# Perceiver kernel, cross-attention: five P\*V runs a batch in place of seven, and the second half of the keys behind tile 10's scores

## Chip, cores and metric

One Trainium2 chip, one core of it. The metric is the device time of one execution in microseconds (us).

## The reference

One layer of cross-attention, self-attention and a small mixture of experts, all in f32, over 16 batches of 64 tokens by 128 features. The change lies in the cross-attention alone: 64 queries a batch attend to 1601 context rows, 16 heads of 8 features.

```
q, k, v = heads(layernorm(x)), heads(ctx), heads(ctx)     # 16 heads of 8
scores = einsum('bhqd,bhkd->bhqk', q, k) / sqrt(8)
scores = where(mask > 0, scores, -10000)                  # mask 16 x 64 x 1601, int32
attn = softmax(scores)
x = x + (einsum('bhqk,bhkd->bhqd', attn, v) merged) @ Wo + bo
```

## The kernel before

The cross-attention goes over the 16 batches one after the other. The keys of a batch are cut into 13 tiles of 128 rows (the last has 65). Every engine has its own program, written out in full, and semaphores tie them together; nothing is scheduled by a tool. The engines' work on a batch b in the main loop (TensorE L780 to L822, ScalarE L564 to L574, VectorE L984 to L1008):

- **Scores** (`scores`, L683): one tile of scores, four matmuls of 256 columns on L669, into one of two wide PSUM banks. The inputs hold no masked place, so the branch without marks is the one that runs. `exp` (L480) turns it into probabilities on ScalarE (L487), which frees the bank.
- **P\*V** (`pv`, L694): the probabilities of one tile times the values, in matmuls 32 output columns wide (L702), the profile shows 16 a tile. They stand in runs: before, tiles 11 and 12 of the batch before; 0 and 1; 2 and 3; 4 and 5; 6 and 7; 8; 9 and 10, seven runs.
- **Fills** (`fill`, L639): a first pass over the scores of batch b + 1, which only finds the largest score of each row. A fill is a matmul of 512 columns on L653 into one of three PSUM banks, 24 a batch, and 2 more that hold four narrow ones each. VectorE's `unit` (L889, L898) reads each and takes the maximum. A fill waits until the unit three before it has run (L648, L649). `FILL_PLAN` (L65) says how many fills stand at each of four places of a round i = 0 to 5 (a round has the scores of tiles 2i and 2i + 1): behind the first scores, behind the P\*V run, behind the second scores, and behind the step.
- **Steps** (`STEPS`, L68): the context of batch b + 2 is turned (T, L615), projected to keys (K, L626) and to values (V, L636), in two halves, and V's second half for batch b + 1. They use the two wide banks too, in turn with the scores, in the order of `wide_uses` (L80): use n waits until use n - 2 has been read. Keys are read twice: `key_hi` on ScalarE (L460), then `key_lo` on VectorE (L879), which frees the bank. T and V are copied out by ScalarE (L446, L473).
- **Row maxima**: when the last unit has run, `find_max` (L903) on VectorE forms the negated maxima, TensorE turns them (`max_rows`, L657, L661, L662), `copy_max` (L922) copies them, and SyncE sends them to the query stack (L294). The first scores of batch b + 1 wait for that (L685).
- **GpSimd** makes the marks of masked places from the mask (L375), copies half of them for the scores (L382), and spreads the queries over the head rows (L366). ScalarE sums the marks (L491).
- **SyncE** issues the DMAs in the order L334 to L346: keys of half 1 to the key stack (L277), context, mask, keys of half 0, the row of maxima (L294).

`exp` of a tile waits for the P\*V of the tile three before it, since `probs` has three buffers (L485).

Of the kernel before, what the change touches and what calls it, by code (L numbers as in the profile page):

```python
# [36 lines left out]
P = 128  # L37
# [27 lines left out]
FILL_PLAN = [(2, 2, 0, 2), (1, 2, 0, 3), (2, 1, 0, 1), (2, 0, 0, 3), (2, 1, 2, 0), (0, 0, 0, 0)]  # L65
# [14 lines left out]
def wide_uses():  # L80
# [16 lines left out]
def cross_attention(nc, io, keep):  # L97
# [6 lines left out]
    with ExitStack() as ctx:  # L104
# [12 lines left out]
        probs = sb("probs", [P, 3, 1024])  # L117
# [3 lines left out]
        a1 = [sb(f"mark_pass1_{i}", [P, SK], BF16) for i in range(2)]  # L121
        a2 = [sb(f"mark_pass2_{i}", [SQ, SK], BF16) for i in range(2)]
# [53 lines left out]
        mark2_ready = sem("mark2_ready")  # L176
# [178 lines left out]
        def _(pool):  # L355
# [14 lines left out]
            def marks(b):  # L370

                if b >= 2:
                    pool.wait_ge(unit_done, FILLS * (b - 1))
                pool.wait_ge(mask_landed, 32 * (b + 1))
                pool.tensor_scalar(a1[b % 2][:, :], mraw[:, :], 0, MARK, ALU.is_le, ALU.mult).then_inc(mark_ready, 1)  # L375
# [15 lines left out]
            marks2(0)  # L391
# [12 lines left out]
            for b in range(B - 2):  # L404
# [7 lines left out]
                marks2(b + 2)  # L412
# [18 lines left out]
        def _(act):  # L431
# [48 lines left out]
            def exp(b, t):  # L480
# [83 lines left out]
            for b in range(B):  # L564
                for i in range(6):
                    exp(b, 2 * i)
                    exp(b, 2 * i + 1)
# [6 lines left out]
                    step(b, i)  # L574
# [3 lines left out]
        def _(pe):  # L578
# [95 lines left out]
            def mark_scores(b, t):  # L674
# [19 lines left out]
            def pv(b, t):  # L694
# [85 lines left out]
            for b in range(B):  # L780
                pe.wait_ge(negmax_copied, b + 1)
                pe.wait_ge(mark2_ready, b + 1)
# [8 lines left out]
                for i in range(6):  # L791
# [28 lines left out]
            pv(B - 1, NT - 2)  # L820
            pv(B - 1, NT - 1)
# [3 lines left out]
        def _(dve):  # L825
# [63 lines left out]
            def unit(b, f):  # L889
# [4 lines left out]
                for i, k in enumerate(fill_units(f)):  # L894
# [4 lines left out]
                                                        in1=a1[b % 2][:, 512 * c:512 * c + w], scale=1.0, scalar=-3.0e38, op0=ALU.add, op1=ALU.max,  # L899
# [71 lines left out]
            nc.vector.tensor_scalar(a1[0][:, :], mraw[:, :], 0, MARK, ALU.is_le, ALU.mult).then_inc(mark_ready, 1)  # L971
# [949 lines left out]
```

## Time and profile before

| | us |
|---|---|
| median of 3 runs | 694.76 |
| lowest and highest run | 693.8, 699.2 |
| the profiled execution | 695.93 |
| its span in the trace | 693.9 |

The profile is of one execution. Its span is what the trace covers; the execution's own time is 2.0 us more. Times inside it count from the start of the span. Engines are PE (TensorE matmul), PEld (its weight loads), DVE (VectorE), ACT (ScalarE), POOL (GpSimd) and SP (SyncE). The starts of matmuls are recorded, their ends are modelled and overlap the next, so distances on TensorE are taken from start to start. "[0.41 <-DVE keys_lo L879]" behind a row is idle time just before it and what ended it.

### The profile page before, as it was taken

The page shows a single profiled execution, that of the slowest core. Times are in us where ns is not written, and L with a number is a line of the kernel's source. Part 1 is how long each engine was busy: PE and PEld are TensorE (multiplying, and loading weights), DVE is VectorE, ACT ScalarE, POOL GpSimd, SP SyncE. Part 2 cuts the span into 40 slices and gives each one's busy share as a digit, 9 for nine tenths or more (in the row PEclk, how much of TensorE's full clock was granted, in tenths as well). Part 3 has the DMA queues.
Part 4 walks back from the last instruction along what each step waited for, and adds up shares of the span by engine and source line. Part 5 has one row for each costly group of instructions (what it writes and reads, how often), then busy time and mean ns, then how long its engine had stood idle before and what let it go on. Part 6 is the DMA issues. An engine that isn't in the chain of part 4 may idle for free. (4 is left out here: it accounts for less than half of the span.)

```text
span 693.9 us, 17212 instructions
## 1 busy us (share of the span) xinstructions
PE 644.2 (93%) x6566; PEld 502.8 (72%) x6566; DVE 402.3 (58%) x1498; ACT 409.7 (59%) x568; POOL 234.6 (34%) x209
## 2 busy tenths in 40 slices
PE   7889899999999999999999999999997888999997
PEld 4556677776777777677777767777665576889997
DVE  6575576757567675756767575576815674411212
ACT  3557666575766657576665757666564865353350
POOL 6356525333352533335253333542052240011110
PEclk9899999999999999999999999999999999999999
DMA  7966455656645564764555566535502000010111
GB/s 163 226 134 148 112 130 136 156 139 143 150 113 129 136 146 113 176 152 108 134 136 143 146 141 148 117 88 132 151 7 64 1 1 16 16 46 31 34 41 31
DMA packets 61539, 75.21 MB, mean 108 GB/s; under 512 B 9448, under 2 KB 45536, under 8 KB 61440
## 3 DMA queue, kind: packets, MB, share of 16 engines
q1 hardware_dynamic: 59074, 72.09, 43.5%
q10 hardware_dynamic: 2366, 1.71, 1.1%
q8 instruction: 74, 1.21, 0.8%
q14 instruction: 25, 0.20, 0.1%
HBM read 33.59 MB, written 0.52 MB: 49 GB/s over the span
## 5 line engine op out<-in xcount | busy, mean ns | idle before, releaser
L898 DVE CUSTOM_DVE_ANT_0 masked_scores_junk<-scores_rows,mark_pass 128x512 bf16<-128x512 f32 (+1 forms) x512 | 266.9, 572 | 152.0 <-PE scores_rows L653 150.4
L487 ACT ACTIVATE probs<-wide 128x1024 f32<-128x1024 f32 (+1 forms) x208 | 212.3, 1023 | 147.5 <-PE wide L669 145.0
L653 PE MATMUL scores_rows<-key_stack,q_pass 96*128 96x512 f32 (+1 forms) x512 | 163.8, 406 | 4.7 <-DVE chunk_max L898 2.7
L669 PE MATMUL wide<-q_pass,key_stack 98*128 98x256 f32 (+1 forms) x832 | 140.4, 294 | 18.7 <-DVE keys_lo L879 14.4
L669 PEld LDWEIGHTS wide<-q_pass,key_stack 98*128 98x128 f32 (+1 forms) x832 | 115.7, 185 | 48.7 <-issue 43.6
L375 POOL TENSOR_SCALAR mark_pass<-mask_raw 128x1601 bf16<-128x1601 int32 x15 | 84.3, 5621 | 185.0 <-DMA mask_raw<-in_mask_BxSxS_if 146.0
L702 PE MATMUL out_acc<-probs,values 128*32 128x128 f32 (+1 forms) x3328 | 115.2, 276 | 0.7 <-issue 0.3
L366 POOL TENSOR_TENSOR q_pass<-q_roles,constants 96x256 fp32r<-96x256 f32 x128 | 75.2, 616 | 91.3 <-PE wide L669 85.0
L702 PEld LDWEIGHTS out_acc<-probs,values 128*32 128x32 f32 (+1 forms) x3328 | 84.1, 109 | 29.7 <-issue 25.5
L653 PEld LDWEIGHTS scores_rows<-key_stack,q_pass 96*128 96x128 f32 x512 | 80.6, 191 | 32.1 <-DVE chunk_max L898 18.3
L1597 ACT ACTIVATE hidden<-moe_bank,b_cols 128x512 f32<-128x512 f32 x64 | 41.3, 689 | 49.9 <-PE moe_bank L1645 48.7
L1733 DVE SCALAR_TENSOR_TENSOR x_tokens<-moe_bank,gates,x_tokens 128x128 f32<-128x128 f32 x64 | 18.0, 345 | 71.9 <-PE moe_bank L1656 71.9
L1656 PEld LDWEIGHTS moe_bank<-w,hidden 128*128 128x128 f32 x512 | 58.2, 192 | 0.5
L1656 PE MATMUL moe_bank<-w,hidden 128*128 128x128 f32 x512 | 58.3, 275 | 0.0
L626 PE MATMUL wide<-context_T,w_k 128*128 128x512 f32 (+1 forms) x128 | 53.6, 544 | 4.6 <-ACT context_T L446 4.6
L636 PE MATMUL wide<-w_v,context_T 128*128 128x128 f32 (+1 forms) x416 | 54.9, 284 | 0.2 <-DVE keys_lo L879 0.2
L636 PEld LDWEIGHTS wide<-w_v,context_T 128*128 128x128 f32 (+1 forms) x416 | 49.9, 193 | 3.4 <-issue 2.8
L460 ACT ACTIVATE keys_hi<-wide,b_k 128x512 fp32r<-128x512 f32 (+1 forms) x48 | 33.8, 706 | 24.1 <-PE wide L626 22.6
L898 DVE DVE_READ_ACCUMULATOR2_ANT chunk_max<- 128x1 f32 x512 | 42.7, 83 | 0.0
L626 PEld LDWEIGHTS wide<-context_T,w_k 128*128 128x128 f32 x128 | 23.6, 203 | 22.2 <-issue 17.0
L879 DVE SCALAR_TENSOR_TENSOR keys_lo<-wide,b_k,keys_hi 128x512 fp32r<-128x512 f32 (+1 forms) x48 | 35.7, 770 | 3.6 <-ACT keys_hi L460 2.6
L446 ACT ACTIVATE context_T<-wide 128x1024 f32<-128x1024 f32 (+1 forms) x32 | 26.7, 833 | 8.2 <-PE wide L615 5.7
(222 smaller groups left out, 589.6 us busy)
## 6 DMA issues: line engine op xcount, KB each, us to landing
key_stack<-keys_hi SPq DMA_DIRECT2D x120, 128.0 KB, 2.4
mask_raw<-in_mask_BxSxS_if SPq DMA_DIRECT2D x32, 400.2 KB, 6.3
key_stack<-keys_hi SPq DMA_DIRECT2D x124, 72.1 KB, 2.1
context<-in_ctx SPq DMA_DIRECT2D x15, 512.0 KB, 4.6
key_stack<-keys_lo SPq DMA_DIRECT2D x60, 128.0 KB, 2.4
key_stack<-keys_lo SPq DMA_DIRECT2D x64, 72.1 KB, 2.1
w<-in_L_ffn_w SPq DMA_DIRECT2D x16, 256.0 KB, 3.0
context<-in_ctx SPq DMA_DIRECT2D x15, 256.0 KB
```

The lines of the kernel that those rows point to most:

```text
L366: op = pool.tensor_tensor(out[:, :, h, :], qr[0:KS, :, b * SQ:(b + 1) * SQ], bd[:, h:h + 1].unsqueeze(1).to_broadcast([KS, NG, SQ]), ALU.mult)
L375: pool.tensor_scalar(a1[b % 2][:, :], mraw[:, :], 0, MARK, ALU.is_le, ALU.mult).then_inc(mark_ready, 1)
L487: nc.scalar.activation(probs[0:r, n % 3, :], bank(use)[0:r, :], ACT.Exp).then_inc(read_of(use), 1)
L626: last = nc.tensor.matmul(bank(use)[:, a - lo:z - lo], wk[:, :], ctxT[:, a:z], start=True, stop=True)
L636: last = nc.tensor.matmul(bank(use)[0:r, P * j:P * j + P], ctxT[:, P * t:P * t + r], wv[:, :], start=True, stop=True)
L653: last = nc.tensor.matmul(s1[n % 3][:, w * i:w * i + w], q1[b % 2][0:KS, P * j:P * j + P], kst[b % 2][0:KS, j // 2, 512 * c:512 * c + w], ...
L669: last = nc.tensor.matmul(s2[0:r, 256 * g:256 * g + 256], kst[b % 2][p0:p1, g, P * t:P * t + r], q2[b % 2][p0:p1, 256 * g:256 * g + 256], ...
L702: last = nc.tensor.matmul(po[32 * c:32 * c + 32, P * half:P * half + P], vx[0:r, b % 2, t, 32 * j:32 * j + 32], probs[0:r, (NT * b + t) % ...
L879: op = nc.vector.scalar_tensor_tensor(out=st_lo[:, lo:hi], in0=bank(use)[:, at:at + hi - lo], scalar=bk[:, 0:1], in1=st_hi[:, lo:hi].bitca ...
L898: op = nc.vector.tensor_tensor_reduce(out=sjunk[:, n % 3, at:at + w], in0=s1[n % 3][:, at:at + w], in1=a1[b % 2][:, 512 * c:512 * c + w], ...
L1597: nc.scalar.activation(hT[:, par, c, 512 * th:512 * th + 512], ps[(k + 2) % 4][:, :], ACT.Relu, bias=col).then_inc(h_copied, 1)
L1656: last = nc.tensor.matmul(ps[6 + g][:, P * (n % 4):P * (n % 4) + P], hT[:, par, c, P * n:P * n + P], w2[:, par, c, :], start=(c == 0), sto ...
```

## The change

- P\*V of a batch stands in five runs: tiles 10, 11 and 12 of the batch before in round 0; none in round 1; tiles 0, 1 and 2 in round 2; 3, 4 and 5 in round 3; 6 and 7 in round 4; 8 and 9 in round 5. `probs` has four buffers, and `exp` waits for the P\*V of the tile four before.
- `FILL_PLAN` moves one fill from round 0 and one from round 2 to round 1. Rounds 0 to 2 have 5, 8 and 3 fills in place of 6, 6 and 4.
- The second half of the keys of batch b + 2 (step 4) is computed behind tile 10's scores instead of behind tile 9's, and `wide_uses` and ScalarE's order follow. VectorE's order is left but for the place of the fills.
- The marks have three buffers, and the scores read them directly: GpSimd's copy (L382) and its semaphore are gone.

```
-FILL_PLAN = [(2, 2, 0, 2), (1, 2, 0, 3), (2, 1, 0, 1), (2, 0, 0, 3), (2, 1, 2, 0), (0, 0, 0, 0)]
+FILL_PLAN = [(1, 2, 0, 2), (2, 3, 0, 3), (2, 0, 0, 1), (2, 0, 0, 3), (2, 1, 2, 0), (0, 0, 0, 0)]
+PV_PLAN = [(), (), (0, 1, 2), (3, 4, 5), (6, 7), (8, 9)]
...
         for i in range(6):
-            uses += [("tile", b, 2 * i), ("tile", b, 2 * i + 1)]
+            uses.append(("tile", b, 2 * i))
+            if i == 5 and b + 2 < B:
+                uses.append(("K", b + 2, 1))
+            uses.append(("tile", b, 2 * i + 1))
...
-            if b + ahead < B:
+            if b + ahead < B and i != 4:
...
-        probs = sb("probs", [P, 3, 1024])
+        probs = sb("probs", [P, 4, 1024])
...
-        a1 = [sb(f"mark_pass1_{i}", [P, SK], BF16) for i in range(2)]
-        a2 = [sb(f"mark_pass2_{i}", [SQ, SK], BF16) for i in range(2)]
+        marks3 = [sb(f"marks_{i}", [P, SK], BF16) for i in range(3)]
...
             def marks(b):
 
-                if b >= 2:
-                    pool.wait_ge(unit_done, FILLS * (b - 1))
+                if b >= 3:
+                    pool.wait_ge(unit_done, FILLS * (b - 2))
+                    await_filled(pool, ("tile", b - 3, NT - 1))
...
-            def marks2(b):
-
-                if b >= 2:
-                    await_filled(pool, ("tile", b - 2, NT - 1))
-                pool.wait_ge(mark_ready, b + 1)
-                pool.tensor_copy(a2[b % 2][:, :], a1[b % 2][0:SQ, :]).then_inc(mark2_ready, 1)
...
-                if n >= 3:
-                    act.wait_ge(pv_done, n - 2)
+                if n >= 4:
+                    act.wait_ge(pv_done, n - 3)
...
                     exp(b, 2 * i)
+                    if i == 5:
+                        step(b, 4)
                     exp(b, 2 * i + 1)
...
-                    step(b, i)
+                    if i != 4:
+                        step(b, i)
...
                     if i == 0 and b > 0:
-                        pv(b - 1, NT - 2)
-                        pv(b - 1, NT - 1)
-                    if i > 0:
-                        pv(b, 2 * i - 2)
-                    if 0 < i < 5:
-                        pv(b, 2 * i - 1)
+                        for t in range(NT - 3, NT):
+                            pv(b - 1, t)
+                    if i == 5:
+                        step(b, 4)
+                    for t in PV_PLAN[i]:
+                        pv(b, t)
...
                     if i == 5:
                         scores(b, NT - 1, masked)
-                        pv(b, NT - 4)
-                        pv(b, NT - 3)
-                    step(b, i)
+                    if i != 4:
+                        step(b, i)
```

How it moves the order. In these rows a score group shows as its branches (with marks, then without): the four `wide<-q_pass` matmuls behind an UNCONDITIONAL_BRANCH are those that run. `scores_rows` are fills, `out_acc` is P\*V (8 to a tile here), and lines of the changed kernel are a few lower. First TensorE in round 1 of one batch, from the fills behind V through tile 2's scores, before:

```order
L653 MATMUL scores_rows<-key_stack,q_pass_1 128x512 x2
L687 COMPARE_AND_BRANCH
L669 MATMUL wide<-q_pass_0,key_stack 128x256 x4
L680 MATMUL wide<-mark_rhs,mark_pass_0 128x512 x6
L669 MATMUL wide<-q_pass_0,key_stack 128x256 x4
L687 UNCONDITIONAL_BRANCH
L669 MATMUL wide<-q_pass_0,key_stack 128x256 x4
L691 UNCONDITIONAL_BRANCH
L653 MATMUL scores_rows<-key_stack,q_pass_1 128x512
L702 MATMUL out_acc<-probs,values 32x128 x16
L653 MATMUL scores_rows<-key_stack,q_pass_1 128x512 x2
```

The same place of the changed kernel:

```order
L648 MATMUL scores_rows<-key_stack,q_pass_1 128x512 x2
L682 COMPARE_AND_BRANCH
L664 MATMUL wide<-q_pass_0,key_stack 128x256 x4
L675 MATMUL wide<-mark_rhs,marks 128x512 x6
L664 MATMUL wide<-q_pass_0,key_stack 128x256 x4
L682 UNCONDITIONAL_BRANCH
L664 MATMUL wide<-q_pass_0,key_stack 128x256 x4
L686 UNCONDITIONAL_BRANCH
L648 MATMUL scores_rows<-key_stack,q_pass_1 128x512 x5
```

One fill, a run of two tiles and two fills have become five fills in a row. Next TensorE between tile 9's narrow fills and the transposes of the maxima, before; K is the `w_k` pair, and tile 10's scores stand between it and the run:

```order
L626 MATMUL wide<-context_T,w_k 128x512
L626 MATMUL wide<-context_T,w_k 128x65
L687 COMPARE_AND_BRANCH
L669 MATMUL wide<-q_pass_0,key_stack 128x256 x4
L680 MATMUL wide<-mark_rhs,mark_pass_0 128x512 x6
L669 MATMUL wide<-q_pass_0,key_stack 128x256 x4
L687 UNCONDITIONAL_BRANCH
L669 MATMUL wide<-q_pass_0,key_stack 128x256 x4
L691 UNCONDITIONAL_BRANCH
L702 MATMUL out_acc<-probs,values 32x128 x8
L661 MATMUL scores_rows<-constants,neg_max_hi_lo 16x128
```

The changed kernel, from the branch of tile 10's scores that runs:

```order
L664 MATMUL wide<-q_pass_0,key_stack 128x256 x4
L686 UNCONDITIONAL_BRANCH
L621 MATMUL wide<-context_T,w_k 128x512
L621 MATMUL wide<-context_T,w_k 128x65
L697 MATMUL out_acc<-probs,values 32x128 x16
L656 MATMUL scores_rows<-constants,neg_max_hi_lo 16x128
```

K now follows tile 10's scores, and tile 9's P\*V has joined tile 8's. Last, the end of the batch on TensorE, from tile 12's scores to V (`w_v`), before:

```order
L687 UNCONDITIONAL_BRANCH
L669 MATMUL wide<-q_pass_0,key_stack 65x256 x4
L691 UNCONDITIONAL_BRANCH
L702 MATMUL out_acc<-probs,values 32x128 x16
L636 MATMUL wide<-w_v,context_T 128x128 x8
```

And in the changed kernel:

```order
L682 UNCONDITIONAL_BRANCH
L664 MATMUL wide<-q_pass_0,key_stack 65x256 x4
L686 UNCONDITIONAL_BRANCH
L631 MATMUL wide<-w_v,context_T 128x128 x8
L778 TENSOR_LOAD any_masked
```

V stands directly behind tile 12's scores.

## Rows read from the trace of the kernel before

**Rows 1.** Window: busy PE, PEld, DVE, ACT, POOL; granted clock, DMA share, GB/s.

```profile
267.62:297.92 30.30, 29.08 (x345) 22.42 (x344) 20.30 (x76) 19.76 (x24) 11.70 (x11) 1.00 0.59 138
```

**Rows 2.** TensorE's timeline of that batch: start, duration, line, work, count.

```profile
271.83 0.71 PE L653 MATMUL scores_rows<-key_stack,q_pass 96*128 96x512 f32 x2
272.38 0.68 PE L669 MATMUL wide<-q_pass,key_stack 98*128 98x256 f32 x4
272.90 0.40 PE L653 MATMUL scores_rows<-key_stack,q_pass 96*128 96x512 f32 x1
273.23 1.08 PE L702 MATMUL out_acc<-probs,values 128*32 128x128 f32 x32
274.24 0.73 PE L653 MATMUL scores_rows<-key_stack,q_pass 96*128 96x512 f32 x2
274.81 0.64 PE L669 MATMUL wide<-q_pass,key_stack 98*128 98x256 f32 x4
...
276.85 0.70 PE L669 MATMUL wide<-q_pass,key_stack 98*128 98x256 f32 x4
...
278.38 1.08 PE L702 MATMUL out_acc<-probs,values 128*32 128x128 f32 x32
...
280.20 1.88 PE L626 MATMUL wide<-context_T,w_k 128*128 128x512 f32 x4
...
284.69 0.74 PE L669 MATMUL wide<-q_pass,key_stack 98*128 98x256 f32 x4 [0.41 <-DVE keys_lo L879]
...
286.79 0.74 PE L669 MATMUL wide<-q_pass,key_stack 98*128 98x256 f32 x4
...
289.39 0.64 PE L669 MATMUL wide<-q_pass,key_stack 98*128 98x256 f32 x4
...
290.68 1.27 PE L626 MATMUL wide<-context_T,w_k 128*128 128x512 f32 x4
...
292.41 0.65 PE L702 MATMUL out_acc<-probs,values 128*32 128x128 f32 x16
292.99 0.28 PE L661 MATMUL scores_rows<-constants,neg_max_hi_lo 128*16 128x128 f32 x1
...
293.95 1.22 PE L669 MATMUL wide<-q_pass,key_stack 98*128 98x256 f32 x8 [0.57 <-DVE keys_lo L879]
...
296.11 2.05 PE L636 MATMUL wide<-w_v,context_T 128*128 128x128 f32 x16
297.92 0.37 PE L669 MATMUL wide<-q_pass,key_stack 98*128 98x256 f32 x1
```

**Rows 3.** TensorE's timeline: the second fill behind tile 4, a lone fill between scores.

```profile
277.96 0.49 PE L653 MATMUL scores_rows<-key_stack,q_pass 96*128 96x512 f32 x1
...
492.49 0.40 PE L653 MATMUL scores_rows<-key_stack,q_pass 96*128 96x512 f32 x1
492.72 0.64 PE L669 MATMUL wide<-q_pass,key_stack 98*128 98x256 f32 x4
```

**Rows 4.** VectorE's timeline: units of the same batch.

```profile
272.34 0.69 DVE L898 CUSTOM_DVE_ANT_0 masked_scores_junk<-scores_rows,mark_pass 128x512 bf16<-128x512 f32 x1 [0.74 <-PE scores_rows L653]
...
277.20 0.69 DVE L898 CUSTOM_DVE_ANT_0 masked_scores_junk<-scores_rows,mark_pass 128x512 bf16<-128x512 f32 x1
...
277.82 0.69 DVE L898 CUSTOM_DVE_ANT_0 masked_scores_junk<-scores_rows,mark_pass 128x512 bf16<-128x512 f32 x1
```

**Rows 5.** ScalarE's timeline: the exp of tile 7, and keys_hi of half 1.

```profile
285.46 1.02 ACT L487 ACTIVATE probs<-wide 128x1024 f32<-128x1024 f32 x1 [1.60 <-PE wide L669]
...
292.05 0.74 ACT L460 ACTIVATE keys_hi<-wide,b_k 128x577 fp32r<-128x577 f32 x1 [0.96 <-PE wide L626]
```

**Rows 6.** Groups of instructions by line and shape: GpSimd's copy of the marks.

```profile
L382 POOL COPY mark_pass<-mark_pass 64x1601 bf16<-64x1601 bf16 x16 | 24.3, 1516 | 0.0
```

**Rows 7.** Timeline of batch 14's end: the row's DMA issue, the next first scores.

```profile
503.49 0.68 SPq L294 DMA_DIRECT2D q_pass<-neg_max_rows  x1
...
505.73 0.50 PE L669 MATMUL wide<-q_pass,key_stack 98*128 98x256 f32 x2 [0.51 <-DMA q_pass<-neg_max_rows]
```

More of the change, by code:

```diff
@@ L370, in marks @@
             def marks(b):
[L372 to L373 removed]
+                if b >= 3:
+                    pool.wait_ge(unit_done, FILLS * (b - 2))
+                    await_filled(pool, ("tile", b - 3, NT - 1))
                 pool.wait_ge(mask_landed, 32 * (b + 1))
[L375 to L382 removed]
+                pool.tensor_scalar(marks3[b % 3][:, :], mraw[:, :], 0, MARK, ALU.is_le, ALU.mult).then_inc(mark_ready, 1)
             def query_lo(g):
@@ L390, in _ @@
             spread(q1[0], 0, q1_ready)
-            marks2(0)
             spread(q2[0], 0, q2_ready)
@@ L484, in exp @@
                 await_filled(act, use)
-                if n >= 3:
-                    act.wait_ge(pv_done, n - 2)
-                nc.scalar.activation(probs[0:r, n % 3, :], bank(use)[0:r, :], ACT.Exp).then_inc(read_of(use), 1)
+                if n >= 4:
+                    act.wait_ge(pv_done, n - 3)
+                nc.scalar.activation(probs[0:r, n % 4, :], bank(use)[0:r, :], ACT.Exp).then_inc(read_of(use), 1)
             def mark_sum(b):
                 act.wait_ge(mark_ready, b + 1)
-                nc.scalar.activation(ajunk[:, :], a1[b % 2][:, :], ACT.Identity, accum_out=asum[:, b % 2:b % 2 + 1]).then_inc(marksum_ready, 1)
+                nc.scalar.activation(ajunk[:, :], marks3[b % 3][:, :], ACT.Identity, accum_out=asum[:, b % 2:b % 2 + 1]).then_inc(marksum_ready, 1)
             def query_hi(part):
@@ L679, in mark_scores @@
                     for n in range(2):
-                        nc.tensor.matmul(s2[0:r, 512 * n:512 * n + 512], a2[b % 2][:, P * t:P * t + r],
+                        nc.tensor.matmul(s2[0:r, 512 * n:512 * n + 512], marks3[b % 3][0:SQ, P * t:P * t + r],
                                          mrhs[:, f, :, :].rearrange("p h q -> p (h q)"), start=False, stop=True, skip_group_check=True)
@@ L702, in pv @@
                     last = nc.tensor.matmul(po[32 * c:32 * c + 32, P * half:P * half + P], vx[0:r, b % 2, t, 32 * j:32 * j + 32],
-                                            probs[0:r, (NT * b + t) % 3, P * j:P * j + P], start=(t == 0 and half == 0), stop=(t == NT - 1), skip_group_check=True)
+                                            probs[0:r, (NT * b + t) % 4, P * j:P * j + P], start=(t == 0 and half == 0), stop=(t == NT - 1), skip_group_check=True)
                 last.then_inc(pv_done, 1)
@@ L781, in _ @@
                 pe.wait_ge(negmax_copied, b + 1)
-                pe.wait_ge(mark2_ready, b + 1)
+                pe.wait_ge(mark_ready, b + 1)
                 masked = pe.value_load(flag[0:1, b % 2:b % 2 + 1], min_val=0, max_val=1)
@@ L819, in _ @@
                         flip_bias()
-            pv(B - 1, NT - 2)
-            pv(B - 1, NT - 1)
+            for t in range(NT - 3, NT):
+                pv(B - 1, t)
         @block.vector
@@ L898, in unit @@
                     op = nc.vector.tensor_tensor_reduce(out=sjunk[:, n % 3, at:at + w], in0=s1[n % 3][:, at:at + w],
-                                                        in1=a1[b % 2][:, 512 * c:512 * c + w], scale=1.0, scalar=-3.0e38, op0=ALU.add, op1=ALU.max,
+                                                        in1=marks3[b % 3][:, 512 * c:512 * c + w], scale=1.0, scalar=-3.0e38, op0=ALU.add, op1=ALU.max,
                                                         accum_out=mx[:, b % 2, j, c:c + 1])
@@ L970, in _ @@
             dve.wait_ge(mask_landed, 32)
-            nc.vector.tensor_scalar(a1[0][:, :], mraw[:, :], 0, MARK, ALU.is_le, ALU.mult).then_inc(mark_ready, 1)
+            nc.vector.tensor_scalar(marks3[0][:, :], mraw[:, :], 0, MARK, ALU.is_le, ALU.mult).then_inc(mark_ready, 1)
             token_stats(1, range(1, NTT))
```

4 lines of the change are left out of this document (removed).

## The prediction

> **What bounds the kernel now.** I read first how one batch in the middle is filled. One steady batch takes 30.30 us, of which TensorE is busy 29.08, VectorE 20.30, ScalarE 19.76 and GpSimd 11.70, at a granted clock of 1.00, the 2.4 GHz level [rows 1]. The reader is to see that TensorE alone is near full, and that the whole batch must be read along TensorE's order. So I read TensorE's timeline next [rows 2], from scores to scores, start to start, since its ends are modelled. Two waits of a batch carry their releaser: tile 7's scores (284.69) and tile 11's (293.95) wait 0.41 and 0.57 us for keys_lo. Two others show only as distance: the second fill after tile 4 starts at 277.96 and the run behind it at 278.38 (it waits for a VectorE unit), and tile 8's scores come 2.10 us after tile 7's.
>
> Three distances carry what follows.
> - *Cost of a P\*V run.* A run of two tiles lasts 1.01 us (273.23 to 274.24), of one tile 0.58 (292.41 to 292.99). So a tile costs 0.43 and a run 0.15 more, inside. A lone fill between two score groups takes 0.23 [rows 3], ahead of a run 0.33 (272.90 to 273.23), and the two fills behind one take 0.57 (274.24 to 274.81) in place of 0.46. So a run costs 0.15 + 0.10 + 0.10 = 0.35 us beside its tiles.
> - *VectorE's pace.* A unit starts 0.51 behind its fill (271.83 to 272.34), and units follow at 0.61 (277.20, 277.82) [rows 2, 4]. With three banks, a fill waits for the unit three before it: the unit at 277.20 lets the fill of 277.96 start [rows 3, 4], 0.76 later.
> - *Turn of a score bank.* Tile 7's scores at 284.69, its exp at 285.46, tile 8's scores in the same bank at 286.79 [rows 2, 5]: from exp to the next use 1.33. The exp starts 0.77 behind scores that had waited (which restart 0.10 late), so 0.67 behind others: 2.00 in all.
>
> **The change part by part.** I walk one steady batch, S for a score group, F for a fill, with times from the start of the stretch.
>
> *S0 to S4 (before: 267.62 to 276.85, 9.23).* Three tiles of P\*V for four (-0.43), one run for two (-0.35), thirteen fills for twelve (+0.23): 8.68 if nothing waits. But now no P\*V stands between V and T: two fills, S2, five fills, S3. Counting from the first of the two, the seventh would start at 0.54 (two fills, the first behind V) + 0.52 (S2) + 4 x 0.23 = 1.98. Its bank comes free when the fourth unit has run: 0.51 + 3 x 0.61 + 0.76 = 3.10. A wait of 1.12, with the restart (277.96 to 278.38 is 0.42, not 0.33) 1.21. Before, the run of tiles 0 and 1 covered that. The stretch becomes 9.89: +0.66. The bounds are 0 (were VectorE ahead) and 1.21 for the wait; the pace is seen, so I take all of it.
>
> *S4 to S7 (7.84 before).* From S4 to the run stays 1.53 (276.85 to 278.38), since the same fill waits for the same units. Three tiles in one run 1.44; S5 straight behind them 0.58 (no score group behind a run without a wait is among the rows: 0.47 to 0.58, I take the upper, as the one at 284.69 with its restart); keys start at 3.55. Before, S7 stood 4.49 behind the keys (280.20 to 284.69) and waited. TensorE's own work between them grows by one tile, 0.43, which about fills the wait. S7 at 3.55 + 4.49 = 8.04: +0.20. Tile 4's exp must now wait for P\*V of tile 0 (the fourth buffer back), which is done at about 2.2; the exp's bank is then free at 3.55, just when the keys want it. Price 0 to 0.3, taken 0.
>
> *S7 to S9 (4.70).* Nothing moves that TensorE waits for: 0.
>
> *S9 to the next S0 (289.39 to 297.92, 8.53).* S9 0.48, eight narrow fills 0.81, S10 0.47: 1.76. The keys want tile 9's bank, free at 0.67 + 1.33 = 2.00: a wait of 0.24. Keys 1.08, entry 0.10, run of two 1.01: the maxima's transposes at 4.20 (0.96 before them and S11 at 292.99 held the wait of 0.57, so 0.35 without): S11 at 4.55. Tile 12 takes the keys' bank. keys_hi starts 1.37 after the keys (290.68 to 292.05) and tile 11 came 1.90 after that [rows 2, 5]: 2.00 + 3.27 = 5.27, where TensorE is ready for S12 at 5.02, a wait of 0.25; S12 is done by 5.85. V of half 0 takes tile 11's bank. Before, tiles 9 and 10 of P\*V stood between (1.01 and 0.10); now nothing but S12 does, and V can start only at 4.55 + 2.00 = 6.55, a wait of 0.70. V lasts 1.81 (296.11 to 297.92): the next S0 at 8.36, so -0.17.
>
> The rest costs nothing. The copies taken from GpSimd, 16 of 1.52 us [rows 6], lay on an engine busy 11.70 of 30.30; that only moves its idle time. Below that stand 0 and the 1.52 us it would gain if TensorE waited for it, which no row shows. Marks in three buffers wait for less than before. On the queue of SyncE, no DMA changes place; keys of half 1 are sent after S12, as before.
>
> *Sum.* +0.66 + 0.20 + 0 - 0.17 = +0.69 a batch: the two runs give back 0.70 and the two keys_lo waits 0.98, and the new waits, for the units, tile 9's exp, keys_lo at S12 and tile 11's exp, take 1.21 + 0.24 + 0.25 + 0.70 = 2.40 (the difference, 0.72, is the same but for rounding). Batches 1 to 13: +9.0. Batch 0 has no old tiles to finish and a longer wait for keys that takes up more: estimate +0.2. Batch 14 has fills but no keys, T or V for cover: between 0.69 and 1.21, estimate +1.1. Batch 15, without fills, has its P\*V bunched behind S4 and S6: estimate +0.5. Together +10.8. On the profiled execution's own 695.93 (span 693.9) that is 706.7; the median of the runs, 694.76, is 1.17 lower: **705.5 us**, 1.5% slower.
>
> One rule of the Trainium skill speaks to the saving: TensorEngine Tiling (Array Packing), Tiling Modes, Key Properties, says that a change of tiling mode drains the engine; P\*V writes 32 columns and its neighbours up to 128. The trace's 0.35 a run agrees. By TensorE: Matmul & The Clock Gate, Single matmul latency, a drain is about 175 ns, so two a run would be an estimate of 0.35 and the saving the same. [...]
>
> **The rivals.**
> - *Faster: the waits merge.* If the time lost before S3 and at V were taken back by waits further on, only the runs would count: 15 batches x 0.70 = 10.5 less, 684.3. It decides from the point where the new waits of a batch sum to less than those freed. For it: 0.98 of waits goes. Against it: the wait before S3 and the one at V stand behind one another on TensorE's own order, with S4's fills held as before.
> - *No change: V is not held.* If tile 11's bank comes free in the 1.3 us that S11 and S12 last, V starts at 5.85 and the batch is 0.70 shorter than I say: 705.5 - 14 x 0.70 = 695.7. For it: before, V shows no wait. Against it: there S11 to V was 2.16 us (293.95 to 296.11), just over the 2.10 that waited scores need.
> - *Slower still: the row of maxima.* S0 waits for the row of maxima to land. In batch 14 it came 2.24 us after the row's DMA was issued (503.49 to 505.73), and waited [rows 7]; in a steady batch no wait for it shows [rows 2]. After the change the row is copied behind keys_lo, at about 5.3 from S9, so issued at 5.5 and landed by 7.75, against S0 at 8.36. For it: only 0.6 is left, and the queue sends twelve key copies ahead of the row. Against it: those start with S7's end, as before. If they hold the row 1.1 us longer, each batch grows by 0.5: 705.5 + 14 x 0.5 = 712.5.
>
> **How the numbers follow.** Forecast 0.62, V not held 0.20, the row late 0.12, waits merge 0.06. A measurement of this kernel tells about 1% from no change, 6.9 us. The forecast's own range is 0.4 to 0.95 a batch, 701 to 710; 0.04 of it lies within 1%. So slower 0.70, same 0.24, faster 0.06. The range runs from the no-change case to the late row: 696 to 712.
>
> **What would show it.** In the changed profile: 5 P\*V runs a batch; VectorE's units from V to S3 without a gap, and S2 to S3 about 2.9 us (2.43 before, 272.38 to 274.81); tile 7's wait for keys near 0; V held by an exp by 0.7; period 31.0. Wrong would be: S3 at fill pace, V straight behind S12, or a wait of S0 for the row.

## The result, and the profile after

The changed kernel takes 706.73 us (median of 4 runs, 706.13 to 715.62), beside 694.28 for the kernel before on the same chip (4 runs): ratio 1.0191, 95% interval 1.0110 to 1.0271. It is slower; whether by as much as 2% the interval leaves open. The profiled execution took 706.73, its span 704.7, where before it was 693.9: +10.8. The forecast was 705.5, and +10.8 on the span. The sum fits better than its terms, as the following shows.

The first view is the busy time of one steady batch (batch 8, from tile 0's scores to the next ones) in its four stretches: PE, PEld, DVE, ACT, POOL, granted clock, DMA share, GB/s. It answers to [rows 1].

```profile
301.79:311.72 9.93, 9.63 (x99) 7.44 (x97) 7.04 (x22) 6.57 (x10) 2.46 (x5) 1.00 0.46 118
311.72:319.75 8.03, 7.92 (x118) 5.55 (x117) 5.21 (x15) 4.91 (x6) 1.15 (x1) 1.00 0.72 165
319.75:324.45 4.70, 4.58 (x56) 3.46 (x53) 4.06 (x14) 2.59 (x3) 4.47 (x1) 1.00 0.55 125
324.45:332.48 8.03, 7.59 (x80) 6.23 (x79) 3.97 (x28) 5.68 (x6) 2.15 (x4) 1.00 0.64 146
```

The stretches are S0 to S4, S4 to S7, S7 to S9 and S9 to the next S0 (S4 is the start of tile 4's scores), at 9.23, 7.84, 4.70 and 8.53 in [rows 2]. So the batch is 30.69 for 30.30, the clock is 1.00 throughout, and the reader is to see where it moved: +0.70, +0.19, 0, -0.50. The next view is TensorE's timeline of the same batch (start, duration, line, work, count), which answers to [rows 2, 3].

```profile
305.17 1.27 PE L631 MATMUL wide<-w_v,context_T 128*128 128x128 f32 x10
306.19 0.71 PE L648 MATMUL scores_rows<-key_stack,q_pass 96*128 96x512 f32 x2
306.80 0.74 PE L664 MATMUL wide<-q_pass,key_stack 98*128 98x256 f32 x4
307.38 2.41 PE L648 MATMUL scores_rows<-key_stack,q_pass 96*128 96x512 f32 x5
309.63 0.68 PE L664 MATMUL wide<-q_pass,key_stack 98*128 98x256 f32 x4
...
311.72 0.70 PE L664 MATMUL wide<-q_pass,key_stack 98*128 98x256 f32 x4
312.25 1.07 PE L648 MATMUL scores_rows<-key_stack,q_pass 96*128 96x512 f32 x2
313.25 1.52 PE L697 MATMUL out_acc<-probs,values 128*32 128x128 f32 x48
314.70 0.74 PE L664 MATMUL wide<-q_pass,key_stack 98*128 98x256 f32 x4
...
319.75 0.74 PE L664 MATMUL wide<-q_pass,key_stack 98*128 98x256 f32 x4
...
321.85 0.74 PE L664 MATMUL wide<-q_pass,key_stack 98*128 98x256 f32 x4
...
324.45 0.64 PE L664 MATMUL wide<-q_pass,key_stack 98*128 98x256 f32 x4
...
326.29 1.26 PE L621 MATMUL wide<-context_T,w_k 128*128 128x512 f32 x4
...
328.82 1.42 PE L664 MATMUL wide<-q_pass,key_stack 98*128 98x256 f32 x8
330.67 2.05 PE L631 MATMUL wide<-w_v,context_T 128*128 128x128 f32 x16 [0.44 <-ACT probs L479]
```

S2 (306.80) to S3 (309.63) is 2.83 for the five fills and their wait; over batches 1 to 13 it is 2.82 to 3.02, median 2.89. VectorE's timeline shows why: its units stand one behind the other at 0.61.

```profile
306.71 0.69 DVE L892 CUSTOM_DVE_ANT_0 masked_scores_junk<-scores_rows,marks 128x512 bf16<-128x512 f32 x1 [0.75 <-PE scores_rows L648]
...
307.33 0.69 DVE L892 CUSTOM_DVE_ANT_0 masked_scores_junk<-scores_rows,marks 128x512 bf16<-128x512 f32 x1
...
307.94 0.69 DVE L892 CUSTOM_DVE_ANT_0 masked_scores_junk<-scores_rows,marks 128x512 bf16<-128x512 f32 x1
...
308.55 0.69 DVE L892 CUSTOM_DVE_ANT_0 masked_scores_junk<-scores_rows,marks 128x512 bf16<-128x512 f32 x1
```

Tile 7's wait for keys_lo is gone (no idle time stands at 319.75). V (330.67) waits for tile 11's exp in every batch, and the keys (326.29) come 1.84 behind S9. ScalarE's timeline gives the exps of tiles 7, 9 and 11; it answers to [rows 5].

```profile
320.52 1.02 ACT L479 ACTIVATE probs<-wide 128x1024 f32<-128x1024 f32 x1 [1.60 <-PE wide L664]
...
325.12 1.02 ACT L479 ACTIVATE probs<-wide 128x1024 f32<-128x1024 f32 x1 [1.47 <-PE wide L664]
...
329.60 1.93 ACT L479 ACTIVATE probs<-wide 128x1024 f32<-128x1024 f32 x2 [1.20 <-PE wide L664]
```

From the start of the exp to the next use of its bank is 1.33 for scores (320.52 to 321.85), but 1.17 for the keys (325.12 to 326.29) and 1.07 for V (329.60 to 330.67). That is where the forecast's walk goes astray, and the experiments ask why.

The rest of the +10.8 is not in steady batches. From the start of batch 1 to that of batch 14 the two kernels take 395.49 (85.02 to 480.50) and 401.02 (85.30 to 486.32): +5.53. One batch in it, batch 7, has a stall of its own (0.80 us, the first row below). Batch 14 takes 27.81 for 25.23, and from the start of batch 15 to the end of the span it is 190.57 for 188.17. TensorE's timeline there, which answers to [rows 7]:

```profile
287.01 0.64 PE L648 MATMUL scores_rows<-key_stack,q_pass 96*128 96x512 f32 x2 [0.80 <-issue]
...
503.49 0.73 PE L664 MATMUL wide<-q_pass,key_stack 98*128 98x256 f32 x4 [1.36 <-issue]
...
514.13 0.74 PE L664 MATMUL wide<-q_pass,key_stack 98*128 98x256 f32 x4 [1.51 <-DMA q_pass<-neg_max_rows]
514.80 2.75 PE L697 MATMUL out_acc<-probs,values 128*32 128x128 f32 x48
```

"issue" is idle time for which the profile shows no semaphore or DMA that was waited for; what stands behind it is told at the end. And the run of three tiles at 514.80, 1.45 elsewhere, takes 2.68 (to the scores at 517.48). The windows show the granted clock, in the last column but two:

```profile
511.00:513.00 2.00, 1.54 (x11) 1.13 (x11) 0.37 (x3) 0.81 (x1) 1.06 (x1) 1.00 0.00 0
513.00:515.00 2.00, 0.87 (x11) 0.73 (x15) 0.00 (x0) 1.21 (x3) 2.00 (x3) 0.98 0.01 4
515.00:517.00 2.00, 2.00 (x44) 2.00 (x40) 0.00 (x0) 0.94 (x1) 1.92 (x3) 0.50 0.04 8
517.00:519.00 2.00, 2.00 (x20) 1.47 (x12) 1.32 (x4) 0.37 (x1) 2.00 (x2) 0.67 0.00 0
```

TensorE was busy 1.54 and 0.87 of 2.00 us in the two windows before, and then ran at 0.50, the 1.2 GHz level, for some 3 us.

### The profile page after: what moved, and what is told of

Read it like the earlier page. It is cut to its first block and busy times, and to the rows that moved or that the text cites. A ratio compares the mean times of both kernels' runs of the same rounds, so it can differ in the third digit from the quotient of the medians.

```text
span 704.7 us, 17179 instructions
## 1 busy us (share of the span) xinstructions
PE 654.7 (93%) x6566; PEld 508.5 (72%) x6566; DVE 402.4 (57%) x1498; ACT 409.3 (58%) x568; POOL 211.0 (30%) x193
## 3 DMA queue, kind: packets, MB, share of 16 engines
q8 instruction: 74, 1.21, 0.8%
## 5 line engine op out<-in xcount | busy, mean ns | idle before, releaser
L892 DVE CUSTOM_DVE_ANT_0 masked_scores_junk<-scores_rows,marks 128x512 bf16<-128x512 f32 (+1 forms) x512 | 264.5, 572 | 143.7 <-PE scores_rows L648 142.3
L648 PE MATMUL scores_rows<-key_stack,q_pass 96*128 96x512 f32 (+1 forms) x512 | 168.8, 411 | 10.0 <-DVE chunk_max L892 2.3
L664 PE MATMUL wide<-q_pass,key_stack 98*128 98x256 f32 (+1 forms) x832 | 145.3, 298 | 8.3 <-DMA q_pass<-neg_max_rows 2.5
L664 PEld LDWEIGHTS wide<-q_pass,key_stack 98*128 98x128 f32 (+1 forms) x832 | 113.8, 185 | 42.0 <-issue 37.5
L378 POOL TENSOR_SCALAR marks<-mask_raw 128x1601 bf16<-128x1601 int32 x15 | 84.3, 5621 | 198.8 <-DMA mask_raw<-in_mask_BxSxS_if 185.8
L648 PEld LDWEIGHTS scores_rows<-key_stack,q_pass 96*128 96x128 f32 x512 | 82.9, 191 | 47.2 <-DVE chunk_max L892 34.4
L697 PE MATMUL out_acc<-probs,values 128*32 128x128 f32 (+1 forms) x3328 | 109.6, 277 | 0.4 <-ACT probs L479 0.3
L697 PEld LDWEIGHTS out_acc<-probs,values 128*32 128x32 f32 (+1 forms) x3328 | 87.0, 110 | 19.7 <-issue 16.3
```

The lines of the kernel that those rows point to most:

```text
L378: pool.tensor_scalar(marks3[b % 3][:, :], mraw[:, :], 0, MARK, ALU.is_le, ALU.mult).then_inc(mark_ready, 1)
L648: last = nc.tensor.matmul(s1[n % 3][:, w * i:w * i + w], q1[b % 2][0:KS, P * j:P * j + P], kst[b % 2][0:KS, j // 2, 512 * c:512 * c + w], ...
L664: last = nc.tensor.matmul(s2[0:r, 256 * g:256 * g + 256], kst[b % 2][p0:p1, g, P * t:P * t + r], q2[b % 2][p0:p1, 256 * g:256 * g + 256], ...
L892: op = nc.vector.tensor_tensor_reduce(out=sjunk[:, n % 3, at:at + w], in0=s1[n % 3][:, at:at + w], in1=marks3[b % 3][:, 512 * c:512 * c + ...
```

## The experiments

Twelve kernels ran. Ratios are to the kernel before on the same chip, with 95% intervals. A batch is measured from tile 0's scores to the next ones, over batches 1 to 13.

**e1, fills spread.** The changed kernel with other places for the fills:

```
-FILL_PLAN = [(1, 2, 0, 2), (2, 3, 0, 3), (2, 0, 0, 1), (2, 0, 0, 3), (2, 1, 2, 0), (0, 0, 0, 0)]
+FILL_PLAN = [(3, 1, 1, 1), (1, 2, 1, 2), (1, 3, 0, 0), (3, 0, 2, 2), (0, 1, 2, 0), (0, 0, 0, 0)]
```

> The changed kernel with only the places of the 26 fills altered (five fills in a row between S2 and S3 and three behind S4 become at most three in a row). My theory, that fills in a row run at VectorE's pace of 0.61 us a unit and not at their own 0.23: the waits before S3 (about 1.2 us a batch), at the second fill behind S4 (0.4) and part of the one at S8 (0.3) go, a steady batch falls from 30.75 to 28.7 to 29.3, the whole to 680 (677 to 688). Rival, that what a batch costs hangs on banks and runs and not on where the fills stand: 706 (703 to 709), with the time lost before S3 turning up again at V or at S7.

Measured: 679.49, 0.9769 (0.9746 to 0.9792); a batch 28.94 (median) for 30.75. TensorE's timeline, same place as above (V, fill, S2, fills, S3):

```profile
288.70 0.48 PE L648 MATMUL scores_rows<-key_stack,q_pass 96*128 96x512 f32 x1
289.08 0.74 PE L664 MATMUL wide<-q_pass,key_stack 98*128 98x256 f32 x4
289.66 0.88 PE L648 MATMUL scores_rows<-key_stack,q_pass 96*128 96x512 f32 x3
290.37 0.65 PE L664 MATMUL wide<-q_pass,key_stack 98*128 98x256 f32 x4
```

S2 to S3 is 1.29 for three fills, 0.24 a fill, so none of them waited. S7 to S9 falls too, from 4.71 to 4.13. The work is the same and 27 us are gone: the place of the fills decides. Here batch 15 and what follows take 188.8 us, 0.7 more than before, and batch 15 starts at a granted clock of 1.00.

**e2, half of each unit.**

```
                     at = (w + w % 2) * i
+                    w = min(w, 256)
```

> The changed kernel, but each of VectorE's units searches only the first 256 of its 512 columns (so half of the maximum search is left out); nothing else changes, the fills still compute 512 columns. My theory, VectorE's pace: S2 to S3 falls from 2.88 us to 1.8 or less, the second fill behind S4 comes at once, a steady batch at 29.2 to 29.5, the whole 685 to 690. Rival, that the gaps between those fills are TensorE's own (its start, its weight loads): S2 to S3 stays at 2.88 and the time at 706 (703 to 709).

Measured: 691.40, 0.9929 (0.9903 to 0.9955). The units then follow at 0.34 (VectorE's timeline):

```profile
297.91 0.42 DVE L893 CUSTOM_DVE_ANT_0 masked_scores_junk<-scores_rows,marks 128x256 bf16<-128x256 f32 x1 [0.33 <-PE scores_rows L648]
...
298.26 0.42 DVE L893 CUSTOM_DVE_ANT_0 masked_scores_junk<-scores_rows,marks 128x256 bf16<-128x256 f32 x1
```

S2 to S3 falls to 2.11 to 2.25, S4 to S7 from 8.03 to 7.53 in the quietest batches. A batch is 29.82 (median), 29.45 in the quietest, for the 29.2 to 29.5 I had expected. So VectorE's pace did hold these fills; the rival (2.88 unchanged) is out. But five fills at 0.34 behind one another still wait: I had expected 1.8 or less. Five single idle times of 0.6 to 1.7 that the profile puts down to "issue" came on top in this execution, and the time is 1.4 us above my range.

**e3, the keys back behind tile 9.** `uses`, ScalarE's order and TensorE's as in the kernel before:

```
-                    if i == 5:
-                        step(b, 4)
                     for t in PV_PLAN[i]:
                         pv(b, t)
...
-                    if i != 4:
-                        step(b, i)
+                    step(b, i)
```

> The changed kernel with the second half of the keys computed behind tile 9's scores again, as before (order of the banks and ScalarE's order too). By the walk of the prediction: the waits for tile 9's exp (0.24) and at tile 12 (0.25) go, tile 11's scores wait again for keys_lo (0.2 to 0.4), V waits longer behind tile 11 (1.85 from S11 to V instead of S12 standing between, 0.7 to 0.9): +0.1 to +0.2 us a batch, 708 (706 to 711). Rival, that the move of the keys is what makes the changed kernel slow: 14 x 0.35 to 0.7 us less, 697 to 702.

Measured: 708.30, 1.0175 (1.0151 to 1.0199); a batch 31.01. S9 to S0 is 8.23 for 8.04, the waits for tile 11's exp at V sum to 9.0 us in 14 for 6.1. Tile 11's scores wait again as expected, but by 0.14 in most batches and not 0.2 to 0.4. The rival, that the keys' move made the kernel slow, is out.

**e9, the keys' move alone**, on the kernel before (TensorE's part of the edit; `uses` and ScalarE's order follow it):

```
+                    if i == 5:
+                        step(b, 4)
                     if i > 0:
                         pv(b, 2 * i - 2)
...
-                    step(b, i)
+                    if i != 4:
+                        step(b, i)
```

> The kernel before with only the move of the second half of the keys (behind tile 10's scores in place of tile 9's; seven runs, old fills). It prices the keys' move without the runs. My theory: tile 11's wait for keys_lo (0.57) turns into one of 0.5 to 0.7 at tile 12, and V has its two tiles of P*V as cover before and after: -0.1 to +0.1 us a batch, 695 (692 to 698). Rival, that the wait freed at tile 11 is a gain of its own: 14 x 0.35 to 0.57 less, 688 to 691.

Measured: 696.67, 0.9999 (0.9974 to 1.0024); a batch 30.46 for 30.41. S10 to S11 loses its wait, S11 to S12 grows from 0.58 to 1.17. The wait moves one tile on and nothing is won or lost. With e3, the keys' move is worth 0 to 0.3 us a batch.

**e4, the buffers only.** The kernel before with `marks3` of three buffers, no second copies and `probs` of four.

> The kernel before with only the side parts of the change: marks in three buffers without GpSimd's second copies, and four buffers for the probabilities; P*V in its seven runs, fills and keys where they were. My theory, that these parts cost and bring nothing: 694.5, within 3 us of before, steady batch 30.3 to 30.5. Rival, that the copies taken from GpSimd let q_pass or the marks come sooner: 14 x 0.2 or more less, under 691. Rival, that the longer marks operands or the exp's freedom move a bank's turn: over 698.

Measured: 696.42, 1.0002 (0.9981 to 1.0023); a batch 30.41. GpSimd is busy 10.22 us a batch for 11.70, and nothing follows from it.

**e12, tile 9's P\*V as V's cover.**

```
-PV_PLAN = [(), (), (0, 1, 2), (3, 4, 5), (6, 7), (8, 9)]
+PV_PLAN = [(), (), (0, 1, 2), (3, 4, 5), (6, 7), (8,)]
...
                         scores(b, NT - 1, masked)
+                        pv(b, 9)
```

> The changed kernel with tile 9's P*V taken out of the run with tile 8 and put behind tile 12's scores, where V waits 0.6 us for tile 11's exp. My theory, that the waits of this end of a batch stand in series: S11 comes 0.43 sooner, S12 still waits for keys_lo on the keys' bank and stays where it is, and the tile with its run (0.43 + 0.35) takes V's wait of 0.6 and a little more: 0 to +0.2 us a batch, 708 (704 to 711). Rival, that V's wait is idle time for the taking: 14 x 0.4 less, 701 (698 to 703).

Measured: 709.32, 1.0203 (1.0165 to 1.0240); a batch 30.89. TensorE's timeline, S11, S12, the tile, V:

```profile
325.98 0.74 PE L664 MATMUL wide<-q_pass,key_stack 98*128 98x256 f32 x4
327.26 0.69 PE L664 MATMUL wide<-q_pass,key_stack 98*65 98x256 f32 x4 [0.54 <-DVE keys_lo L874]
327.88 0.65 PE L697 MATMUL out_acc<-probs,values 128*32 128x128 f32 x16
328.46 2.05 PE L631 MATMUL wide<-w_v,context_T 128*128 128x128 f32 x16
```

V no longer waits, but S12 now waits for keys_lo, 0.54 in this batch and 0.43 in most. S11 comes 0.44 sooner behind S10 than in the changed kernel (2.65 for 3.09), S12 doesn't (3.82 in both): the two waits stand in series, and filling one opens the other.

**e8, the kernel before with spread fills.**

```
-FILL_PLAN = [(2, 2, 0, 2), (1, 2, 0, 3), (2, 1, 0, 1), (2, 0, 0, 3), (2, 1, 2, 0), (0, 0, 0, 0)]
+FILL_PLAN = [(3, 2, 1, 1), (2, 3, 0, 3), (1, 2, 1, 0), (1, 1, 2, 2), (0, 0, 1, 0), (0, 0, 0, 0)]
```

> The kernel before (seven runs, keys behind tile 9) with only the places of its 26 fills altered: three, two, one and one behind S0, the run, S1 and V, then 2, 3, 0, 3 / 1, 2, 1, 0 / 1, 1, 2, 2 / 1 behind S9. My theory, that fills are what the kernel before lost time to as well (the second behind S4 waits 0.4, and S7, S8, S11 wait in turn for keys and exps that start late): a steady batch falls from 30.41 to 29.0 to 29.4, the whole to 677 (673 to 684), so that the spreading of fills is worth more than the change of runs. Rival, that the waits for keys_lo (1.0 a batch) bound the kernel before whatever the fills do: 690 to 695.

Measured: 681.57, 0.9773 (0.9732 to 0.9814); a batch 29.26. Seven runs with fills laid out for them are as fast as the changed kernel with fills laid out for it (e1, 0.9769). So the number of runs made no difference that shows here.

**e5, five runs without the waits.** Keys as in e3, fills as in e1, and

```
+PV_PLAN = [(), (), (0, 1, 2), (3, 4, 5), (), (6, 7, 8)]
...
                         scores(b, NT - 1, masked)
+                        for t in (9, 10):
+                            pv(b, t)
```

with 11 and 12 left for the next batch.

> Five P*V runs without the waits: the spread fills of e1, the keys of half 1 behind tile 9 as before, and the runs as 11, 12 of the last batch (behind S0), 0 to 2 (S4), 3 to 5 (S6), 6 to 8 (S10), and 9, 10 behind S12, where they stand between tile 11's exp and V as in the kernel before. My theory, that a batch is work plus the waits that the order leaves open: no keys_lo wait at S7 or S11, no exp wait at the keys or V; S9 to S0 about 8.0 with one tile more of P*V in it than e1 has, S0 to S4 about 8.2, a steady batch at 27.6 to 28.2, the whole 660 (654 to 667). Rival, that the waits only move (TensorE is held by the keys' way through ScalarE, VectorE and the DMAs or by the row of maxima): S7, S11 or S0 wait again and the batch stays at e1's 28.9, 679 (674 to 682).

Measured: 668.50, 0.9599 (0.9552 to 0.9645). One undisturbed batch, busy time by engine as in the first view:

```profile
253.02:280.98 27.96, 27.96 (x343) 22.60 (x343) 20.19 (x76) 19.41 (x22) 9.83 (x9) 1.00 0.64 151
```

TensorE is busy 27.96 of 27.96: the profile shows no idle time, at 2.3 us less than [rows 1] (e11 below shows 0.3 that was still hidden in it). But the median batch is 28.32 and the slowest 29.20. TensorE's timeline shows mainly two kinds of idle time that come now and then:

```profile
212.68 0.74 PE L658 MATMUL wide<-q_pass,key_stack 98*128 98x256 f32 x4 [0.95 <-issue]
...
310.11 0.74 PE L658 MATMUL wide<-q_pass,key_stack 98*128 98x256 f32 x4 [0.94 <-DMA q_pass<-neg_max_rows]
...
367.12 0.73 PE L658 MATMUL wide<-q_pass,key_stack 98*128 98x256 f32 x4 [0.42 <-DMA q_pass<-neg_max_rows]
```

The forecast's late row of maxima shows here, where the batch is 2 us shorter, and not in the changed kernel's steady batches. The total lies 1.5 us above my range.

**e7, two runs of e5 split.**

```
-PV_PLAN = [(), (), (0, 1, 2), (3, 4, 5), (), (6, 7, 8)]
+PV_PLAN = [(), (), (0, 1), (3, 4), (), (6, 7, 8)]
...
                     next_fills(third)
+                    if i in (2, 3):
+                        pv(b, 3 * i - 4)
```

> The kernel of e5 with two of its five runs split: tile 2 of P*V behind S5 and tile 5 behind S7 (0, 1 / 2 / 3, 4 / 5 / 6 to 8 / 9, 10 / 11, 12: seven runs a batch). It measures what a run costs where few waits are left to hide it. By the prediction's 0.35 us a run: 15 x 0.70 = 10.5 us above e5 (8 to 13). Rival, that a run costs only what shows inside it, 0.15: 4.5 above e5 (3 to 6). Rival, that S7 or S8 then waits for keys_lo or an exp anyway and hides it: within 2 us of e5.

Measured: 668.17, 0.9580 (0.9524 to 0.9635), no slower than e5. In the quietest batches it is 28.33 for 27.92. Between S4 and S9 it is 11.42 for 10.97 (medians), +0.45 for two runs in place of 0.70. In the whole time even that is gone: in e5 the waits for the row of maxima sum to 2.9 us in 4, here to 1.6 in 2. So of 0.35 a run the batches show 0.20 to 0.23, and of my three expectations the last, within 2 us of e5, holds for the medians. Four runs of each, 665.28 to 669.96 and 663.50 to 670.54, rule out the 8 to 13 us of my theory; the 3 to 6 of the first rival they make unlikely but don't rule out.

**e6 and e10, no branch.** A score group chooses by a branch between a form with marks and one without. Both kernels leave the form with marks out:

```
-                with pe.If(masked > 0):
-                    score_rows(b, t, 0, KS, True)
-                    mark_scores(b, t)
-                    score_rows(b, t, KS, KS + 2, False).then_inc(wide_filled, 1)
-                with pe.Else():
-                    score_rows(b, t, 0, KS + 2, True).then_inc(wide_filled, 1)
+                score_rows(b, t, 0, KS + 2, True).then_inc(wide_filled, 1)
```

e6 is the changed kernel:

> The changed kernel without the branch around a score group (the form for a batch with masked keys, which these inputs never take, is left out). It tells why a freed bank was taken up sooner by keys and V (1.85 us behind S9 and 1.86 behind S11) than by scores (S7 to S8 2.10). My theory, that the score group's wait stands ahead of a branch of TensorE's sequencer, which is run only after the wait: S7 to S8 falls to 1.85, S11 to S12 by 0.1 to 0.25, the third and later steps of the others not at all; 0.3 to 0.5 us a batch, 700 (697 to 704). Rival, that V and keys are sooner since they need less of their operands or of the exp: S7 to S8 stays at 2.10, and the time at 706 (703 to 709).

e10 is the kernel before:

> The kernel before without the branch around a score group (the form for a batch with masked keys, never taken by these inputs, is left out), to be set beside e6, the changed kernel without it. My theory, that the branch brings single stalls (the 0.96 of batch 7 and the 1.4 in batch 14 of the changed kernel) and that the change's own cost stands without it: batches equal within 0.05, S7 to S8 at 1.85, each batch at 30.2 to 30.4 against e6's 30.63, the whole 690 (687 to 693), 1.0 to 1.3% under e6's 699.0. Rival, that the change costs only through such stalls: this kernel as slow as e6, 697 to 700.

Measured: e6 698.99, 1.0045 (1.0016 to 1.0073); e10 685.29, 0.9841 (0.9817 to 0.9865). TensorE's timeline of e6 at S7, S8 and S9:

```profile
314.28 0.74 PE L664 MATMUL wide<-q_pass,key_stack 98*128 98x256 f32 x4
...
316.14 0.73 PE L664 MATMUL wide<-q_pass,key_stack 98*128 98x256 f32 x4
316.71 0.99 PE L648 MATMUL scores_rows<-key_stack,q_pass 96*128 96x512 f32 x2
...
318.99 0.65 PE L664 MATMUL wide<-q_pass,key_stack 98*128 98x256 f32 x4
```

S7 to S8 is 1.86 for 2.10: score groups now take up a freed bank as soon as keys and V do. But S8 to S9 grows from 2.60 to 2.85, as the second fill waits for the same unit as ever, and S11 to S12 falls 0.16 that V waits longer. So the steady batch of the changed kernel gains only 0.12 (30.63). Of the 8.0 us between the two spans 2.8 lie in batches 1 to 13, 1.7 in batch 14 and 3.2 ahead of batch 0, which starts at 51.2 here and between 50.9 and 54.5 over all kernels. The kernel before gains 0.68 a batch (29.73), since its tiles 7 and 11 waited for keys_lo with nothing behind them to give it back: S4 to S7 falls by 0.25, S9 to S0 by 0.25. Waits of TensorE's weight loads, changed kernel and then e6:

```profile
PEld wide L664 <- issue: 37.5, 112, 1.8
```

```profile
PEld wide L664 <- issue: 8.4, 38, 0.4
```

My expectation for e10, 690, was too high by 5, as I had not counted the branch at tiles 7 and 11, and e10 is 2.0% under e6 where I had said 1.0 to 1.3%. What it was to tell apart is clear: the change costs 0.90 us a batch without the branch (30.63 for 29.73) and 0.34 with it.

**e11, e5 without the branch.**

> The kernel of e5 (five runs, spread fills, tiles 9 and 10 of P*V before V) without the branch around a score group (the form for masked keys is left out). Its batches stood between 27.92 and 29.20 us, and I want to know which part of that hangs on the branch. My theory, single stalls of TensorE with the branch: batches within 0.1 of 27.9, the whole 658 (654 to 662). Rival, that S0 waits for the row of maxima, which comes late now that a batch is short: S12 to S0 still between 3.38 and 4.58, the whole at 664 to 669.

Measured: 657.03, 0.9441 (0.9413 to 0.9470). The total lies in my range. Eight of the batches 1 to 13 lie within 27.62 to 27.68, below the 27.9 I had expected, and S12 to S0 is 3.38 to 3.44, so the rival (S0 waits for the row) is out. The five others have up to 0.7 more, nearly all of it between S10 and S11, where TensorE's timeline shows tile 11 waiting for keys_lo in four of them:

```profile
242.81 1.21 PE L658 MATMUL wide<-q_pass,key_stack 98*128 98x256 f32 x8 [0.33 <-DVE keys_lo L861]
```

## Why the forecast was right, and where it was not

The forecast was 705.5 (696 to 712) and slower; measured are 706.73, slower by 12 us in the medians. By its steps, in us (batch figures are medians of batches 1 to 13):

| step | forecast | measured |
|---|---|---|
| S0 to S4 | +0.66 | +0.68 (9.25 to 9.93) |
| S4 to S7 | +0.20 | +0.20 (7.83 to 8.03) |
| S7 to S9 | 0 | 0 |
| S9 to S0 | -0.17 | -0.48 (8.52 to 8.04) |
| batches 1 to 13 | +9.0 | +5.5, 0.9 of it batch 7's stall |
| up to and with batch 0 | +0.2 | +0.3 |
| batch 14 | +1.1 | +2.6 |
| batch 15 and what follows | +0.5 | +2.4 |

- *The fills before S3.* "1.12, with the restart 1.21" and S3 at "about 2.9" hold (2.89), and e1 and e2 show the cause: other places take the wait away, and a faster unit shortens it. The places of the fills alone are worth 1.8 us a batch.
- *S4 to S7.* The order of the terms and the price 0 for tile 4's exp hold: 8.03 for 8.04.
- *S9 to S0* is the mis-sized term. I took the turn of a bank from two score groups, "2.00 in all", and used it for the keys and for V. They turn in 1.84 and 1.85, so the maxima's scores S11 stand at 4.37 behind S9 and not 4.55, V at 6.22 and not 6.55, S0 at 8.03 and not 8.36. Of the rows behind the 2.00, S7 to S8 had a branch in it, and keys and V have none (e6: 1.86 without it). The waits themselves are there: 0.44 for the exp at V (forecast 0.70), and 0.15 at S12 (forecast 0.25), where the timeline shows no idle time but S12 starts 0.31 behind the end of keys_lo, as in e12, where it does wait. e12 shows the two in series.
- *Batches 14 and 15.* "+1.1" and "+0.5" are near what the order alone gives: e6 less e10 is 1.47 in batch 14, and e1's batch 15 costs +0.7. The rest is a stall of 1.36 at tile 7 of batch 14, and the clock at half behind a wait of 1.51 for the row of maxima: S0 to S12 of batch 15 last 18.65, 16.14 in the kernel before, and 17.02 in e1, whose clock stays at 1.00. I had no term for either. Together they happen to make up what the V term is short of: 3.5 us too much in the steady batches, 3.5 too little outside them. That the total comes within 1.2 us is in part luck, and less good evidence for the walk than it looks.
- *The rivals.* "The waits merge" is out: the batch grew by 0.34, and it took other places for the fills (e1, e5) to make it shorter than before. "V is not held" is out (14 waits). "The row of maxima" is out for steady batches, and in at the end of batch 14, where the wait is 1.51 for 0.51 before.
- *The edits priced at nothing* cost nothing: e4 for the buffers and copies, e9 for the keys.

The price of a run, 0.35, is the other term that is too large. e7 shows 0.23 a run between S4 and S9, 0.20 in the quietest batches and nothing in the whole; and S2 to S3, 2.43 before with three fills and a run of two tiles and 1.29 in e1 with the three fills alone, leaves 0.28 for the run beside its tiles of 0.43. The forecast hardly leans on it: before S3 VectorE's units set the time, and behind S4 the walk counts the runs by their lengths in the rows. By the Trainium skill (TensorEngine Tiling (Array Packing), Tiling Modes, Key Properties: a change of tiling mode drains the engine; TensorE: Matmul & The Clock Gate, Single matmul latency: a drain is about 175 ns) the estimate would be 0.35 a run. The 0.20 to 0.28 of the runs lie below it.

## What to carry to other kernels

An order that is laid out by hand is laid out as one piece: here a run taken out from between three fills, and two fills more that the change put beside them, made five in a row, and the same fills spread out gave 27 us back. What the run's absence and what the two fills did apart from each other, no run shows. And what the fewer runs were to save can't be seen in the time: five and seven runs are equal once the fills are laid out for them (e1 and e8, e5 and e7). Before a saving on a busy engine is counted, ask what stood behind the removed piece and what paces it. The turn of a buffer depends on who takes it up next: take it from a row with the same kind of taker, or give it a range. And where a total is right, the terms should be checked one by one, since two misses can cancel.

The version to keep is e5 or e7 (0.960 and 0.958 of the time before, both with the branch kept): keys where they were, fills spread, tiles 9 and 10 between tile 12's scores and V.

## What the runs showed of the hardware

- *A wait ahead of a branch.* A score group that waits starts 0.25 us sooner without its branch (S7 to S8 2.10 and 1.86), one that doesn't wait no sooner (S9 to S10 1.29 and 1.29, S4 to S5 2.98 and 2.97). The wait stands ahead of the branch in the program, so the branch is taken only when the bank is free. The trace has the branches themselves (`COMPARE_BRANCH` of L682, 0.21 us each): that of tile 8 starts at 321.59, just behind the end of the exp that frees the bank (321.55), and ends 0.06 before the scores; that of tile 10 starts 1.22 before its scores, while TensorE still works on fills. The Trainium skill, Perfetto Trace Analysis, Sequencer Loop, says that an engine's instruction goes into a queue and waits there, while a control instruction is carried out by the sequencer itself; the trace agrees, with 0.25 us here.
- *Single stalls.* With the branch, single idle times of 0.5 to 1.9 us that no wait explains ("issue": 0.80 and 1.36 in the changed kernel, five in e2) stand in some batches. In the profiles of the three kernels without it none does: e6 has its batches 1 to 13 within 30.62 to 30.66, e10 within 29.72 to 29.75. e7 has the branch and no such stall either. The trace shows what they are: TensorE's instructions come late. First the branches of the changed kernel between 500 and 504.5 us (ns, least, median and most), then the loads of instructions on DMA queue q8 in the changed kernel and in e6 (number, MB, share):

```profile
L682 PEldq COMPARE_BRANCH  x2: 208/1168/2127, 501.3 to 503.5; - x2
```

```profile
q8 instruction: 74, 1.21, 0.8%
```

```profile
q8 instruction: 49, 0.80, 0.5%
```

The branch ahead of the 1.36 us takes 2.13 in place of 0.21. It ends at 503.43, 2.57 us after a load of 16 KB on q8 began (500.86). All 16 branches over 0.5 us and all 14 idle times of this kind over 0.5 us in the cross-attentions of all the profiles end 2.5 to 2.9 us after such a load began, each of which began over 10 us after the one before it (median in the changed kernel 6.5). The form with marks is code of TensorE alone, and without it the loads on q8 fall from 74 to 49. Why some loads begin so late is open; in e6 they often do, and nothing stalls.
- *Half clock.* e2, e3 and e12 have it in batch 15 too, and so has e6, behind a wait of 1.26 us and without a branch; e1, with a wait of 1.47 at the same place and TensorE busy 1.50 and 1.04 of 2.00 us in the two windows there, hasn't. So the idle time ahead of it is not all that decides. What it cost is read from the rows (a run at 2.68 in place of 1.45); how to avoid it was not tried.
